# mLSTM head norms: the scaling of each cell moves from VectorE to ScalarE

**Trace summary.** The page is one execution under the profiler, slowest core; times in us unless marked ns, Lnnn a source line. Parts: engine busy times, 40 slices in busy tenths (PEclk is TensorE's granted clock), DMA queues, the critical chain, the costliest instruction groups (busy, mean ns, idle before and its releaser), DMA issues.

```text
span 392.7 us, 6491 instructions; the slowest of 8 cores (391.2 to 392.7 us)
## 1 busy us (share of the span) xinstructions
PE 353.4 (90%) x2381; PEld 303.6 (77%) x2381; DVE 231.4 (59%) x493; ACT 201.1 (51%) x448; POOL 96.1 (24%) x121
## 2 busy tenths in 40 slices
PE   6977779679888879886999999999999999999995
PEld 6575576567675668765999989989899898989894
DVE  4578966277587694787566544564645626464423
ACT  3314657257474444313834436765666656656441
POOL 7842722035274455452521000000000000000000
PEclk9986998959999999999999999999999999999999
DMA  7555898974496320311110001543150423300001
GB/s 170 172 142 155 182 145 190 123 150 103 118 207 127 99 90 2 108 55 53 56 53 3 2 0 55 152 117 108 54 156 6 143 72 107 108 1 2 1 2 53
DMA packets 48879, 35.77 MB, mean 91 GB/s; under 512 B 7752, under 2 KB 46416, under 8 KB 48848
## 3 DMA queue, kind: packets, MB, share of 16 engines
q1 hardware_dynamic: 48048, 34.56, 36.1%
q10 hardware_dynamic: 800, 0.80, 0.7%
HBM read 28.53 MB, written 6.82 MB: 90 GB/s over the span
## 4 chain that ended last, share of the span: by engine, by line
PE 64%; DVE 14%; DMA 5%; ACT 5%; issue 4%; POOL 4%; SPq 3%; POOLq 0%; ACTq 0%; DVEq 0%
PE bankA L1756 10%; PE bankB L1776 7%; PE bankC L1776 6%; PE bankC L1756 6%; PE bankB L1756 6%; PE bankE L1776 4%; PE bankD L1776 4%; PE bankC L1557 2%; DMA split<-f_dram 2%; PE bankD L1667 2%; ACT E L821 2%; PE bankE L1522 2%; DMA xh<-in_x 2%; SPq L527 1%; PE bankD L1568 1%
## 5 line engine op out<-in xcount | busy, mean ns | idle before, releaser
L1430 DVE TENSOR_TENSOR hidr<-kf,hidr 128x512 fp32r<-128x512 f32 x64 | 45.1, 704 | 86.5 <-ACT kf L993 86.3
L748 POOL TENSOR_TENSOR E<-E,GP 128x512 f32<-128x512 f32 (+1 forms) x32 | 37.3, 1171 | 59.6 <-DVE GP L1146 59.3
L1756 PE MATMUL bankA<-qkhl,split 128*128 128x512 f32 (+1 forms) x192 | 44.0, 367 | 0.0
L991 ACT ACTIVATE hidr<-bankA,b1p 128x512 fp32r<-128x512 f32 (+1 forms) x32 | 20.3, 634 | 37.4 <-PE bankA L1756 37.4
L1756 PEld LDWEIGHTS bankA<-qkhl,split 128*128 128x128 f32 x192 | 31.3, 189 | 4.9 <-issue 0.3
L1776 PEld LDWEIGHTS bankB<-split,hidr 128*128 128x128 f32 x240 | 32.0, 189 | 3.4 <-DVE hidr L1430 1.4
L1776 PE MATMUL bankB<-split,hidr 128*128 128x256 f32 x240 | 33.9, 282 | 0.7 <-DVE hidr L1430 0.7
L1776 PE MATMUL bankC<-split,hidr 128*128 128x256 f32 x240 | 33.9, 282 | 0.0
L1776 PEld LDWEIGHTS bankC<-split,hidr 128*128 128x128 f32 x240 | 31.0, 191 | 0.1
L963 ACT ACTIVATE GP<-bankC 128x512 f32<-128x512 f32 (+1 forms) x32 | 17.4, 545 | 25.7 <-PE bankC L1557 25.4
L1756 PE MATMUL bankB<-qkhl,split 128*128 128x256 f32 (+1 forms) x144 | 28.6, 340 | 1.2 <-DVE qkhl L1276 1.2
(11 more groups left out here) (307 smaller groups left out, 736.6 us busy)
## 6 DMA issues: line engine op xcount, KB each, us to landing
wraw<-in_w SPq DMA_DIRECT2D x16, 512.0 KB, 3.7
split<-f_dram SPq DMA_DIRECT2D x48, 96.0 KB
f_dram<-split SPq DMA_DIRECT2D x16, 256.0 KB, 4.1
qk_tm<-in_w SPq DMA_DIRECT2D x8, 512.0 KB, 3.7
wqkv_sb<-in_w SPq DMA_DIRECT2D x8, 512.0 KB, 4.4
split<-qk_dram SPq DMA_DIRECT2D x48, 64.0 KB, 3.0
qk_dram<-qkhl SPq DMA_DIRECT2D x4, 512.0 KB, 4.4
xh<-in_x SPq DMA_DIRECT2D x4, 128.0 KB, 4.7
```

The lines of the kernel that those rows point to most:

```text
L748: nc.gpsimd.tensor_tensor(e, e, GW[:, u % 2, :, 0:slots(c), :], ALU.add).then_inc(p_ready, 1)
L991: nc.scalar.activation(hidr[:, n % RING, 0, i * w:(i + 1) * w], bank("up", n)[:, i * w:(i + 1) * w], ACT.Relu, bias=b1p[:, e, k:k + 1])
L1430: nc.vector.tensor_tensor(hidr[:, n % RING, 1, :], hid[:, n % RING, :], hidr[:, n % RING, 0, :].bitcast(F32), ALU.subtract).then_inc(hid_s ...
L1756: ins = nc.tensor.matmul(dst[:, o:o + chunks * P], w1p[e % 2][w][:, c, k * P:(k + 1) * P], x3[s][:, c, tokens], start=m == 0, stop=m == le ...
```

**Starting point.**

| what | value |
|---|---|
| time, median of 3 runs (lowest to highest) | 399.01 us (395.38 to 430.48) |
| the profiled execution | 394.49 us, its span 392.7 us |
| busy: TensorE, VectorE, ScalarE, GpSimd | 353.4, 231.4, 201.1, 96.1 us |
| chain that ended last: PE, DVE, ACT, POOL | 64%, 14%, 5%, 4% of the span |
| first half's head norms on VectorE | 168.37 to 174.09 us |
| second half's head norms on VectorE | 206.02 to 207.79 and 214.71 to 216.48 us |

**Computes.**

```python
h = jnp.einsum('bnst,bntd->bnsd', C / (normalizer + EPS_BACKEND), vh)
h = h.transpose(0, 2, 1, 3)
mean = h.mean(-1, keepdims=True)
var = h.var(-1, keepdims=True)
hn = (h - mean) * jax.lax.rsqrt(var + NORM_EPS) * outnorm_weight
...
x = x + hn.reshape(B, S, E)
```

**Change tried.** GpSimd makes a second factor for each cell, minus mean times reciprocal root. ScalarE computes `xh * rstd + shift` in place, one operation for each cell, and VectorE multiplies by the weight and adds to the residual, once each for the four cells of a pair. VectorE waits for ScalarE where it waited for GpSimd.

```diff
                     rsqrt(2 * HT, mv_h[:, half, p, :, 1], X_EPS, rstd_h[:, half, p, :], head_stats, half * NP + p + 1, head_rstd)
+                    pool.wait_ge(head_rstd, 3 * (half * NP + p) + 1)
+                    nc.gpsimd.tensor_tensor(shift_h[:, half, p, :], mv_h[:, half, p, :, 0], rstd_h[:, half, p, :], ALU.mult)\
+                      .then_inc(head_rstd, 1)
+                    pool.wait_ge(head_rstd, 3 * (half * NP + p) + 2)
+                    nc.gpsimd.tensor_scalar(shift_h[:, half, p, :], shift_h[:, half, p, :], -1.0, None, ALU.mult)\
+                      .then_inc(head_rstd, 1)
...
+            def scale_head(half, p):
+                act.wait_ge(head_rstd, 3 * (half * NP + p + 1))
+                for i in range(2 * HT):
+                    r = xh[:, half * HT + i % HT, (2 * p + i // HT) * XD:(2 * p + i // HT + 1) * XD]
+                    ins = nc.scalar.activation(r, r, ACT.Identity, bias=shift_h[:, half, p, i:i + 1],
+                                               scale=rstd_h[:, half, p, i:i + 1])
+                ins.then_inc(head_scaled, 1)
...
+                if name[0] == "nh":
+                    scale_head(*name[1:])
...
             def normalize_head(half, p):
-                dve.wait_ge(head_rstd, half * NP + p + 1)
-                cells = [(i, half * HT + i % HT, slice((2 * p + i // HT) * XD, (2 * p + i // HT + 1) * XD)) for i in range(2 * HT)]
-                for i, t, r in cells:
-                    ins = nc.vector.scalar_tensor_tensor(xh[:, t, r], xh[:, t, r], mv_h[:, half, p, i, 0:1], onw_bc[:, r],
-                                                         ALU.subtract, ALU.mult)
-                link(ins)
-                for i, t, r in cells:
-                    ins = nc.vector.scalar_tensor_tensor(x1[:, t, r], xh[:, t, r], rstd_h[:, half, p, i:i + 1],
-                                                         x1[:, t, r], ALU.mult, ALU.add)
-                link(ins)
+                dve.wait_ge(head_scaled, half * NP + p + 1)
+                ts, r = slice(half * HT, (half + 1) * HT), slice(2 * p * XD, 2 * (p + 1) * XD)
+                link(nc.vector.tensor_tensor(xh[:, ts, r], xh[:, ts, r], onw_bc[:, r].unsqueeze(1).to_broadcast([P, HT, 2 * XD]),
+                                             ALU.mult))
+                link(nc.vector.tensor_tensor(x1[:, ts, r], x1[:, ts, r], xh[:, ts, r], ALU.add))
```

More of the change, by code:

```diff
@@ L273, in decoder_kernel @@
         ln2_stats, ln2_rstd, ln2_ready = sem("ln2_stats"), sem("ln2_rstd"), sem("ln2_ready")
-        head_stats, head_rstd = sem("head_stats"), sem("head_rstd")
+        head_stats, head_rstd, head_scaled = sem("head_stats"), sem("head_rstd"), sem("head_scaled")
         ln3_stats, ln3_rstd, ln3_ready = sem("ln3_stats"), sem("ln3_rstd"), sem("ln3_ready")
@@ L336, in decoder_kernel @@
         rstd_h = sb("rstd_h", [P, NHALF, NP, 2 * HT])
+        shift_h = sb("shift_h", [P, NHALF, NP, 2 * HT])
         qk_tm = sb("qk_tm", [P, 2, 2 * D])
```

**Effect.** Slower: a run takes 0.89% more time than it did.

| | before | changed |
|---|---|---|
| time, median of 13 runs each (lowest) | 399.29 us (395.38) | 402.11 us (399.37) |
| ratio | | 1.0089, interval 1.0051 to 1.0127 |
| spans of the eight cores, profiled execution | 391.2 to 392.7 us | 393.0 to 398.3 us |
| busy on the slowest core: VectorE, ScalarE, GpSimd | 231.4, 201.1, 96.1 us | 226.0, 206.5, 97.6 us |

The kernel became 0.9% slower, some 3.6 us, which is inside the range of the forecast and inside 2%. (Executions disturbed on one die are left out of the ratio.) VectorE lost 5.4 us of work, and the time did not follow.

A forecast was written before the change was run, and what follows sets the result against it. VectorE was taken to set the pace in the two head norms, through a chain of waits. Delays of 0.7 + 0.75 + 0.5, about 2 us, on undisturbed runs of 395.4 to 399.0 gave 399.5 us, range 394.5 to 404.

The forecast's parts named there:

- the range of the forecast: Whole kernel: 394.5 to 404 us around 399.5; within 2% was given chance 0.9.
- the collision of VectorE with GpSimd's weight subtraction: First half's head norms: one VectorE cell took 2.42 of 3.00 us; the change removes this, its 2.1 us lost to waiting.
- priced a scaling: Head norms on ScalarE: each scaling of 64 columns takes 0.22 to 0.25 us, estimated from 0.42 for 256 columns.
- 0.7 was forecast: First half's head norms: VectorE ends near 174.8, 0.7 us later than before.
- 0.75 was: Second half's head norms: the second pair, and the transposes of x3 with it, end 0.75 us later.
- the forecast's own terms: Second half: GpSimd's shifts with handing over 0.65 us and four scalings 0.95 replace 0.9 us of VectorE time.
- the mask's part: Second half: GpSimd's triangular mask starts 0.65 us later, a score bank comes free later, costing TensorE some 0.5 us.
- the forecast growth of 2 us: Whole kernel: 0.7 + 0.75 + 0.5, about 2 us or half a per cent slower.
- Its way to a slower end: Before both x3 transposes TensorE idles longer, its clock falls, first expert steps slow: about 408 us; slower by over 2%, chance 0.08.
- the first expert steps: After the x3 transposes: they run at a lower granted clock, and the kernel then takes about 408 us.

**Why the prediction was right in direction and small in size.**

The main cause, outright: the change moved the scaling from VectorE to ScalarE inside the chain of waits, and ScalarE needs more time for it there than VectorE gives back. Four scalings of 64 columns take 1.43 us; VectorE saves 0.9 us for a pair. In the first half the eight scalings also stand behind ScalarE's gate functions. In the second, GpSimd's two shift operations add 0.61 us ahead of each pair's scalings, and ahead of a mask that TensorE's score products wait for. The work freed on VectorE, 5.4 us, some 2.1 of it the hold-up beside GpSimd's weight subtraction, is time in which it now waits.

Two stretches show it, each the same within 0.05 us on all eight cores: from the mean and variance of the first half's first pair to that half's x3 transposes, 12.23 us before and 13.87 after, and from there to the second half's x3 transposes, 42.42 and 44.20. The rest of the kernel is unchanged at 173.6. With copies in place of the scalings, all waits kept, the first stretch fell from 13.87 to 12.65 us and the second from 44.20 to 43.47; with the scalings ahead of the gate functions the first fell to 11.70. With the second half put back as it was, the second stretch returned to 42.4 on five cores (42.7 on three) and the first stayed at 13.87.

- The forecast said that the collision of VectorE with GpSimd's weight subtraction goes away and that nothing is gained by it, because ScalarE comes to the norms only after its gates. Right: the 3.00 us group shrank to operations of 0.42, and the norms start on ScalarE 0.03 us after the gates' last function.
- It priced a scaling at 0.22 to 0.25 us, from a row of 256 columns without scale and shift per partition. This is the step that was mis-sized: one takes 0.43 us, and one starts 0.33 us after another ((2.77 - 0.43) / 7). Eight took 2.77 us instead of 1.9, four 1.43 instead of 0.95. So the first half lost 1.64 us where 0.7 was forecast, and the second half's norms 1.19 where 0.75 was (the forecast's own terms, 0.65 + 0.95 - 0.9, give 0.70). With the mask's part the forecast growth of 2 us became 3.4. The Trainium skill, "ScalarE: Activation LUTs", section "What ACT_TABLE_LOAD costs", gives 186 ns plus 0.833 ns a column for an operation with immediate scale and bias, 93 ns more for each that is read per partition, and an overlap of 93 ns; by it the estimate is 425 ns with both, 332 from start to start, and 239 for a copy. The trace agrees, with 430, 334 and 246 ns.
- It said that GpSimd's two shift operations cost 0.65 us each time and hold up a mask, 0.5 us for TensorE. Right: they took 0.61 us at the second pair, and the mask's part was 0.6; with the first pair's shift made behind the mask the second stretch became 0.62 us shorter.
- Its way to a slower end was a fall of TensorE's clock. The fall came at the first x3 transposes: TensorE idled 2.8 us ahead of them (1.2 before), and the granted clock of the 25 us around them was 0.93 on all eight cores (1.00 before). Ahead of the second it idled 1.6 us (0.4 before), and there the clock stayed at 1.00. The fall cost nothing in the profiled execution. In the windows of the changed kernel's slowest core it is the 1.2 GHz level while the first up-projection runs:

```profile
182.50:185.40 2.90, 2.87 (x13) 2.90 (x14) 2.83 (x3) 0.17 (x1) 2.63 (x1) 0.50 0.00 0
185.40:188.00 2.60, 2.53 (x14) 2.21 (x12) 2.46 (x6) 0.32 (x1) 0.00 (x0) 0.92 0.50 186
```

That up-projection took 2.90 us instead of 1.65, and the fillers behind it were done at 187.93, 0.22 us before the turning of the gates, for which VectorE's running sums set the time. With more filler matmuls in this gap and the next (42 instead of 28, 22 instead of 13) the clock stayed at 1.00 on three cores, and they had the same two stretches, 13.87 and 44.2 us; on the other five it fell, the fillers ran too long, and the second stretch was 45.3. So the step that failed on this path is that the first expert steps set the time there: VectorE's running sums did.

- The time itself was forecast as 399.5 us, which is the 2 us of growth on a start near 397.5, between the runs known then; over 13 runs the kernel before has a median of 399.29. So the 402.11 lies 2.6 us above the forecast, in part for the growth and in part for the start.

What stays open: in other executions the fall can cost. In two other profiles with the first half changed in the same way the fillers ended too late at the lower level: with the second half put back three cores turned the gates 0.3 us late, and with the shift made behind the mask one core 0.3 and one 1.0 us. How often that happens in the timed runs of the changed kernel was not measured; the totals, 3.6 us slower with an interval of 2 to 5, beside 3.4 in the stretches, leave room for some 1.7 us of it and show none.

**What to carry to other kernels.**

Moving work to an idle engine pays only where it runs beside the chain; in a chain of one engine after another it is the price of the operation there, with each handing over, that counts, and ScalarE's price for a small cell lies in the fixed part and in the operands read per partition more than in the columns: without such operands an operation took 0.18 us for 16 columns, 0.25 for 64 and 0.38 for 256, and with scale and shift per partition 0.43 for 64. Look up where the new work stands in that engine's queue: in the first half the place behind the gate functions cost 2.17 us, the scale and shift 1.22. And look behind the operations that are put into a third engine's queue for what waits there, as the mask did.

**What the hardware showed that I had not expected.**

Filling an idle gap of TensorE did not reliably keep its clock, and could cost time. With 14 fillers more in the gap ahead of the first x3 transposes, the clock held there on six cores and fell behind the next gap, of 1.8 us, which made the second stretch 1.55 us longer; left as it was, it fell where nothing waited. In the kernel before, the same gap of 1.7 to 1.9 us left the clock at 1.00 on all eight cores, and with the scalings ahead of the gate functions it fell behind it on one core of eight. What decides between them is not shown. Fillers stretch with the clock as well: 13 took 2.42 us at 2.4 GHz and 4.03 us when most of them ran at 1.2.

Two of VectorE's operations that read two tiles of SBUF were held beside GpSimd's weight subtraction and ended just behind it. With the scalings ahead of the gate functions a multiplication of 0.42 us took 1.07 and ended 0.28 us behind the subtraction; in the kernel before, one cell of 0.28 us took 2.42 and ended 0.1 us behind it. The Trainium skill, "SBUF — State Buffer", section "Who interferes with whom", says that a VectorE instruction with two SBUF inputs contends with a GpSimd instruction that reads SBUF, and that ScalarE waits on no one; the trace agrees, ScalarE's four scalings taking 1.44 us beside the subtraction and 1.43 or 1.44 without it.
